# A decoder layer on eight cores: the expert sums of the feed-forward on one engine and in another order, and the scan's projections at other places

**Trace summary.** How to read it: one execution, slowest core, us unless ns; L and a number is a source line. 1 busy time by engine, 2 the same in 40 slices (tenths; PEclk the granted TensorE clock), 3 DMA queues, 4 the chain that set the end, 5 groups by cost and what they waited for, 6 DMA issues and landing times. The chain is left out here.

```text
span 961.7 us, 15744 instructions; the slowest of 8 cores (948.5 to 961.7 us)
## 1 busy us (share of the span) xinstructions
PE 851.8 (89%) x6188; PEld 514.3 (53%) x6188; DVE 599.6 (62%) x961; ACT 349.2 (36%) x626; POOL 363.5 (38%) x210
## 2 busy tenths in 40 slices
PE   3999998778888888788999999999889856999997
PEld 3777887555555543434444444444324644666664
DVE  6433300778888834826646877787415439999992
ACT  2232331343333310300256656666651332433331
POOL 3121110444554411640245579666763011212120
PEclk9999999699999999899989999999999987999999
DMA  7111100910000016370275330600009239999921
GB/s 193 64 44 44 44 1 10 276 47 25 25 25 24 25 34 175 95 188 24 76 188 188 71 65 2 132 2 2 3 18 307 123 106 326 339 345 341 356 104 44
DMA packets 30378, 108.22 MB, mean 113 GB/s; under 512 B 7456, under 2 KB 7840, under 8 KB 28256
## 3 DMA queue, kind: packets, MB, share of 16 engines
q1 hardware_dynamic: 30304, 107.21, 36.4%
HBM read 95.53 MB, written 11.67 MB: 111 GB/s over the span
## 5 line engine op out<-in xcount | busy, mean ns | idle before, releaser
L1120 DVE TENSOR_REDUCE c_neg_max<-c_ps_max 128x1 f32<-128x1024 f32 x128 | 150.1, 1215 | 65.3 <-PE c_ps_max L1359 64.6
L1271 ACT ACTIVATE c_pt<-c_ps_s 128x512 f32<-128x512 f32 x256 | 139.1, 595 | 79.0 <-PE c_ps_s L1333 67.2
L1050 POOL TENSOR_TENSOR c_pt_pair<-c_pt 128x2048 f32<-128x2048 f32 x32 | 146.0, 4572 | 41.9 <-ACT c_pt L1271 41.9
L1538 DVE SCALAR_TENSOR_TENSOR c_f_tw<-c_f_tw,f_g 128x512 f32<-128x512 f32 (+1 forms) x192 | 128.5, 730 | 0.4
L1333 PE MATMUL c_ps_s<-c_qs,c_ks 100*128 100x512 f32 x256 | 95.4, 446 | 8.0 <-ACT c_pt L1271 5.6
L1586 POOL TENSOR_TENSOR c_f_tw<-c_f_tw 128x768 f32<-128x768 f32 x16 | 32.8, 2050 | 144.6 <-ACT c_f_tw L1601 144.6
L1359 PE MATMUL c_ps_max<-c_ks,c_qs 98*128 98x512 f32 x256 | 77.8, 424 | 9.6 <-DVE c_neg_max L1120 4.8
L1333 PEld LDWEIGHTS c_ps_s<-c_qs,c_ks 100*128 100x128 f32 x256 | 44.3, 191 | 77.2 <-ACT c_pt L1271 57.4
L295 PE MATMUL t_bank<-t_xnt_hi,t_w_hi 128*128 128x512 f32 x192 | 76.5, 398 | 3.6 <-DVE kq L241 2.1
L295 PE MATMUL t_bank<-t_xnt_lo,t_w_hi 128*128 128x512 f32 x192 | 76.0, 396 | 0.0
L295 PE MATMUL t_bank<-t_xnt_hi,t_w_lo 128*128 128x512 f32 x192 | 75.9, 395 | 0.0
(11 more groups left out here) (189 smaller groups left out, 1480.5 us busy)
## 6 DMA issues: line engine op xcount, KB each, us to landing
c_f_tw<-in_tw SPq DMA_DIRECT2D x16, 3456.0 KB, 22.9
t_stage<-in_wqkv SPq DMA_DIRECT2D x12, 512.0 KB, 4.1
c_ks<-k_hi SPq DMA_DIRECT2D x8, 512.0 KB, 7.0
c_qs<-q_hi SPq DMA_DIRECT2D x16, 256.0 KB, 11.2
t_xin<-in_x SPq DMA_DIRECT2D x4, 512.0 KB, 8.5
a_xs<-in_x SPq DMA_DIRECT2D x8, 256.0 KB, 2.7
a_wo_s<-in_wo SPq DMA_DIRECT2D x8, 256.0 KB, 6.9
ahead<-in_ctx_t SPq DMA_DIRECT2D x1, 2048.0 KB, 13.7
```

The lines of the kernel that those rows point to most:

```text
L1050: pool.tensor_tensor(pt_pair[:, n % 2, :, :], pt[:, (i - 1) % 4, :, :], pt[:, i % 4, :, :], ALU.add).then_inc(pair_set, 1)
L1120: dve.tensor_reduce(neg_max[:, g % 2, u:u + 1], ps_max[u % 2][:, :, :].rearrange("p t n -> p (t n)"), AX.X, ALU.max, negate=True).then_inc ...
L1271: act.activation(pt[:, i % 4, h, :], ps_s[h % 2][:, :], ACT.Exp, scale=SCALE).then_inc(exp_set, 1)
L1538: dve.scalar_tensor_tensor(out=of[:, 0, :], in0=of[:, e + 1, :], scalar=g_s[:, e:e + 1], in1=of[:, 0, :], op0=ALU.mult, op1=ALU.add).then_ ...
```

**Timings so far.**

- time, median of 3 runs: 963.05 us (962.23 to 964.03)
- time of the profiled execution: 963.46 us
- its span, slowest of 8 cores: 961.7 us (the cores: 948.5 to 961.7)
- busy over the span: TensorE 851.8, VectorE 599.6, GpSimd 363.5, ScalarE 349.2 us
- scan, 230 to 280 us: busy in 50 us: TensorE 42.95, VectorE 41.56, GpSimd 25.92, ScalarE 18.43 us
- feed-forward, 880 to 900 us: busy in 20 us: TensorE 19.63, VectorE 20.00, ScalarE 6.86, GpSimd 3.77 us
- the same stretch: DMA engines 100% busy, 347 GB/s; granted TensorE clock 1.00
- feed-forward, 780 to 800 us: TensorE 7.06 us busy, granted clock 0.66

**Reference program.**

```python
def step(carry, xs):                     # the scan, one step per chunk of 64 tokens
    p_q = softmax(einsum('bnhd,bDhd->bnhD', qi, W_in), axis=1)
    o = einsum('bnhD,bDhd->bnhd', p_q, W_out)
    ...                                  # W_in, W_out decay and take a gradient step
o @ Wo.T                                 # "y projections"

h = relu(x @ gate_w1.T + gate_b1)        # the feed-forward
g = (h @ gate_w2.T + gate_b2).mean(axis=1)              # 8 weights per batch element
mW1 = W1 + einsum('be,efh->bfh', g, TW1)
mb1 = b1 + g @ Tb1
mW2 = W2 + einsum('be,ehf->bhf', g, TW2)
mb2 = b2 + g @ Tb2
u = gelu(einsum('bsh,bfh->bsf', x, mW1) + mb1)
out = einsum('bsf,bhf->bsh', u, mW2) + mb2
```

**Patch.** In the feed-forward VectorE sums all eight experts itself; GpSimd's pair add and ScalarE's scaling are gone. The sums of block f's W1 go by turns with those of block f-1's W2, so each W2 is finished one block later than before; the last sum of W2 is written to `w2` directly. Block 0's W1 is summed alone, and w_lo of blocks 0 and 1 is made as soon as their W1 is there. b2's sums move to the end, beside the last W2. In the scan the projections have five places in an iteration in place of four: one new place is behind `probabilities_by_row(even)`, one behind `outputs(even, c)`, and the one at the end is gone; an even and an odd iteration hold four each, before five and three.

```diff
--- before.py
+++ after.py
@@ -719,7 +719,8 @@
                 if j == NJ - 1:
                     i.then_inc(y_mm, 1)
 
-            PIECES = ((1, 2, 1, 1), (0, 1, 1, 1))
+
+            PIECES = ((1, 1, 1, 1, 0), (0, 1, 1, 1, 1))
             due = [0, 0]
 
             def projections(c, place):
@@ -745,6 +746,7 @@
                 projections(c, 1)
                 if learns(even):
                     probabilities_by_row(even)
+                projections(c, 2)
                 if learns(odd):
                     tokens_by_row(odd)
                 if exists(odd):
@@ -753,14 +755,14 @@
                     gradients(even)
                 if exists(even):
                     outputs(even, c)
+                projections(c, 3)
                 if learns(odd):
                     values_by_state(odd)
-                projections(c, 2)
+                projections(c, 4)
                 if exists(even + 2):
                     scores(even + 2)
                 if turns(c):
                     wout_transposes(c)
-                projections(c, 3)
             for n in range(due[0], TILES * NJ):
                 projection(n)
 
@@ -1488,7 +1490,6 @@
     EARLY = len(early_in)
     RING = len(ring)
     SPLIT = 3
-    SUMS = E - 1
     W1 = KT * P
     ex = ExitStack()
     with ex:
@@ -1507,16 +1508,19 @@
         g_set, g_mm = sem("g_set"), sem("g_mm")
         b1_set, b2_set, sum1_set, sum2_set = sem("b1_set"), sem("b2_set"), sem("sum1_set"), sem("sum2_set")
         w_hi_set, w_set = sem("w_hi_set"), sem("w_set")
-        scaled_set, pair_set = sem("scaled_set"), sem("pair_set")
         u_mm, u_set = sem("u_mm"), sem("u_set")
         o_mm, out_set = sem("o_mm"), sem("out_set")
         block = ex.enter_context(nc.Block())
+
+        def sums_of(blocks):
+
+            return E * blocks
 
         @block.sync
         def _(sp):
             for f in range(EARLY, FT):
                 wait(sp, w_set, f - RING + 1)
-                wait(sp, sum2_set, SUMS * (f - RING + 1))
+                wait(sp, sum2_set, sums_of(max(0, f - RING + 1)))
                 sp.dma_start(tw_s[f % RING][:, :, :], tw[f]).then_inc(tw_in[f % RING], 16)
             for k in range(OT):
                 for h in range(GPB):
@@ -1527,10 +1531,10 @@
 
         @block.vector
         def _(dve):
-            def summed(parts, experts, between=None):
-
-
-                for e in range(experts):
+            def summed(parts, experts, first_expert=0, between=None):
+
+
+                for e in range(first_expert, experts):
                     if e == 2 and between is not None:
                         weights_lo(between)
                     for of, done, first in parts:
@@ -1543,20 +1547,22 @@
                 dve.tensor_tensor(w_lo[:, f % SPLIT, :], tw_s[f % RING][:, 0, 0:W1], w_hi[:, f % SPLIT, :].bitcast(F32),
                                   ALU.subtract).then_inc(w_set, 1)
 
-            def weights(f):
-                dve.wait_ge(tw_in[f % RING], 16 * (f // RING) + 16)
-                of1, of2 = tw_s[f % RING][:, :, 0:W1], tw_s[f % RING][:, :, W1:]
-                both = (of1, sum1_set, SUMS * f), (of2, sum2_set, SUMS * f)
-                summed(both[:1] if f == 0 else both, E - 2, f - 1 if f > 1 else None)
-                dve.wait_ge(pair_set, f + 1)
-                dve.wait_ge(sum1_set, SUMS * f + E - 2)
-                dve.tensor_tensor(of1[:, 0, :], of1[:, 0, :], of1[:, E - 1, :], ALU.add).then_inc(sum1_set, 1)
-                if f == 0:
-                    summed(both[1:], E - 2, 0)
-                dve.wait_ge(sum2_set, SUMS * f + E - 2)
+            def first_part(f):
+                return tw_s[f % RING][:, :, 0:W1], sum1_set, sums_of(f)
+
+            def second_part(f):
+                return tw_s[f % RING][:, :, W1:], sum2_set, sums_of(f)
+
+            def first_weights(f):
+                summed((first_part(f),), E, E - 2)
+
+            def second_weights(f):
+                of, done, first = second_part(f)
+                summed((second_part(f),), E - 1, E - 2)
+                dve.wait_ge(done, first + E - 1)
                 wait(dve, o_mm, f - SPLIT + 1)
-                dve.tensor_tensor(w2[:, f % SPLIT, :], of2[:, 0, :], of2[:, E - 1, :], ALU.add).then_inc(sum2_set, 1)
-
+                dve.scalar_tensor_tensor(out=w2[:, f % SPLIT, :], in0=of[:, E, :], scalar=g_s[:, E - 1:E],
+                                         in1=of[:, 0, :], op0=ALU.mult, op1=ALU.add).then_inc(done, 1)
 
             dve.tensor_reduce(hsum[:, :], hs[:, :, :].rearrange("p h t -> p t h"), AX.X, ALU.add).then_inc(g_set, 1)
             dve.wait_ge(g_set, 1)
@@ -1566,11 +1572,23 @@
             dve.wait_ge(g_mm, 1)
             dve.tensor_tensor(g_s[:, :], bank[0][:, :E], gb2_s[:, :], ALU.add).then_inc(g_set, 1)
             dve.wait_ge(g_set, 3)
-            weights(0)
-            summed(((b1_s[:, :, :], b1_set, 0), (b2_s[:, :, :], b2_set, 0)), E)
+            b1_part, b2_part = (b1_s[:, :, :], b1_set, 0), (b2_s[:, :, :], b2_set, 0)
+            dve.wait_ge(tw_in[0], 16)
+            summed((first_part(0),), E - 2)
+            first_weights(0)
+            summed((b1_part,), E // 2)
+            weights_lo(0)
+            summed((b1_part,), E, E // 2)
             for f in range(1, FT):
-                weights(f)
-            weights_lo(FT - 1)
+                dve.wait_ge(tw_in[f % RING], 16 * (f // RING) + 16)
+                summed((first_part(f), second_part(f - 1)), E - 2, 0, f - 1 if f > 2 else None)
+                first_weights(f)
+                second_weights(f - 1)
+                if f == 1:
+                    weights_lo(f)
+            summed((second_part(FT - 1), b2_part), E - 2, 0, FT - 1)
+            second_weights(FT - 1)
+            summed((b2_part,), E, E - 2)
             dve.wait_ge(b2_set, E)
             for k in range(OT):
                 for h in range(GPB):
@@ -1579,30 +1597,13 @@
                     dve.scalar_tensor_tensor(out=part, in0=bank[k * GPB + h][:, :], scalar=b2_s[:, 0, k:k + 1],
                                              in1=part, op0=ALU.add, op1=ALU.add).then_inc(out_set, 1)
 
-        @block.gpsimd
-        def _(pool):
-            for f in range(FT):
-                pool.wait_ge(scaled_set, 2 * f + 2)
-                pool.tensor_tensor(tw_s[f % RING][:, E - 1, :], tw_s[f % RING][:, E - 1, :], tw_s[f % RING][:, E, :],
-                                   ALU.add).then_inc(pair_set, 1)
-
         @block.scalar
         def _(act):
             def weights_hi(f):
-                act.wait_ge(sum1_set, SUMS * (f + 1))
+                act.wait_ge(sum1_set, sums_of(f + 1))
                 wait(act, u_mm, GPB * (f - SPLIT + 1))
                 act.activation(w_hi[:, f % SPLIT, :], tw_s[f % RING][:, 0, 0:W1], ACT.Copy).then_inc(w_hi_set, 1)
 
-            def scaled(f):
-
-                act.wait_ge(tw_in[f % RING], 16 * (f // RING) + 16)
-                for e in (E - 2, E - 1):
-                    of = tw_s[f % RING][:, e + 1, :]
-                    act.activation(of, of, ACT.Copy, scale=g_s[:, e:e + 1]).then_inc(scaled_set, 1)
-
-            act.wait_ge(g_set, 3)
-            scaled(0)
-            scaled(1)
             weights_hi(0)
             act.wait_ge(b1_set, E)
             for f in range(FT):
@@ -1614,8 +1615,6 @@
                     act.wait_ge(u_mm, GPB * f + h + 1)
                     act.activation(u[:, f % 2, n], bank[4 + GPB * (f % 2) + h][:, :], ACT.Gelu_apprx_tanh,
                                    bias=b1_s[:, 0, f:f + 1]).then_inc(u_set, 1)
-                if f + 2 < FT:
-                    scaled(f + 2)
 
         @block.tensor
         def _(pe):
@@ -1634,7 +1633,7 @@
 
             def output(f):
                 pe.wait_ge(u_set, GPB * (f + 1))
-                pe.wait_ge(sum2_set, SUMS * (f + 1))
+                pe.wait_ge(sum2_set, sums_of(f + 1))
                 for k in range(OT):
                     for h in range(GPB):
                         i = pe.matmul(bank[k * GPB + h][:, :], w2[:, f % SPLIT, k * P:(k + 1) * P],
```

**Outcome.** Change in run time: -1.4%.

The changed kernel takes 0.9863 of the time of the kernel before, with a 95% interval of 0.9833 to 0.9893: 963.05 us becomes about 950 us, a gain of 10 to 16 us. The two profiled executions took 963.46 and 951.58 us. Ratios here leave out executions in which some cores ran at a lower granted clock, with which the medians over 20 runs each are 964.02 and 963.79 us, and the last two experiments, which have only such executions, are read for the scan alone.

What follows compares the result with a forecast made beforehand. VectorE was taken to set the feed-forward's pace, TensorE close behind. From 963 us, 7 us off in the feed-forward and 2 us off in the scan gave 954 us, 946 to 961 in 8 of 10 cases.

Steps and rivals of the forecast that it cites:

- VectorE's period in the feed-forward: Steady feed-forward: sixteen sums at 0.53 us plus one w_lo and a small extra, about 9.3 us a block instead of 9.48.
- sums of one part that follow each other: Feed-forward block on VectorE: two successive sums of one part add 0.2 to 0.3 us to 9.1 us.
- The steady gain: Steady feed-forward: about 0.17 us saved in each of 13 blocks, 2 us, with TensorE also at 9.3 us a block.
- The start of the feed-forward: First feed-forward blocks: W2 one block later, no GpSimd beside it; block 0 about 3 us earlier, block 1 7, block 2 5.
- The scan, forecast 2 us: Scan: a projection put ahead of TensorE's 12.4 us wait for ScalarE's evacuation gains 2 us, uncertain by 5.
- The strongest way to the other side: Feed-forward: sums stay at 0.66 us without GpSimd, 11.2 us a block, about 980 us in all; chance of slower 0.07.

Runs made afterwards that it cites:

- the last two experiments: Kernel before, only projections moved: even iterations' second one behind `probabilities_by_row(even)`, scan 189.34 us; each iteration's end one behind `outputs(even)`, scan 191.22 us.

**Why the prediction was right in its direction and range, and where a term of it was off.**

**The main cause.** The changed kernel is faster by 1.4% (0.9863, 0.9833 to 0.9893) because two stretches that VectorE paced became shorter: the feed-forward by 6.5 us (178.1 to 171.6, mean of the cores) and the scan by 5.3 us (193.8 to 188.4). In the feed-forward GpSimd's add no longer holds VectorE's sums up (9.48 to 9.32 us a block), and VectorE now does first what TensorE needs first, so that block 2 begins 4.6 us earlier. In the scan one projection in every second iteration no longer stands ahead of transposes that VectorE waits for, which is 4.6 of the 5.3 us. Each part made alone gave its stretch nearly the same time: 171.5 us for the feed-forward and 188.2 us for the scan. The forecast was 954 us, 946 to 961; the ratio gives about 950.

**VectorE's period in the feed-forward, forecast 9.3 us a block, measured 9.32.** The argument was that sixteen sums take no longer than twelve, since GpSimd's add had been holding the twelve up by about 1.6 us a block. That was shown: with the add put back beside the new order, the longest sum is 2.07 us and the period 9.48; with VectorE alone, in either order, the longest is 0.76 us and the period 9.32. The Trainium skill, "SBUF — State Buffer", section "Who interferes with whom", says that a VectorE instruction with two inputs in SBUF contends with a GpSimd instruction that reads SBUF, and that the later one blocks until the other is done. The traces agree for fifteen of the sixteen adds of a core: the add takes 1.88 us, the sum that begins 0.1 us behind it ends 0.3 us behind it, and the eight sums around it take about 1.6 us more than two stretches of four. The add of block 2 took 3.96 us itself, and the sums beside it ran at full pace. The forecast also put 0.2 to 0.3 us on sums of one part that follow each other, with no row for it; the last four sums of a block, where this happens, take 2.37 us, 0.25 more than four sums by turns (2.12).

**The steady gain, forecast 2 us, measured 1.9.** Twelve periods between blocks 2 and 14 fell from 113.8 to 111.9 us. TensorE, which the forecast put at 9.3 us a block as well, left little room for more: it is now busy for 19.96 of 20 us and does not wait for VectorE there, while VectorE is busy for 19.82.

**The start of the feed-forward, forecast 5 us, measured 4.6.** Block 0's w_lo came 2.0 us earlier (3 forecast), block 1's 6.3 (7) and block 2's 4.6 (5). The reading named the sums of W2 that VectorE did ahead of block 1's w_lo; it left out four sums of block 2, another 2.1 us (807.70 to 809.81), that stood ahead of it too and that the change also moves behind it. The order alone, with GpSimd's add kept, brought block 2 forward by 3.25 us and the stage by 3.15; VectorE alone in the old order brought the stage 2.5. Neither is the whole, and 0.9 us need both.

**The scan, forecast 2 us, measured 5.3: the term that was mis-sized.** The prediction priced it by TensorE's wait for ScalarE ahead of the token transposes (12.4 us), counting a projection put into that pause. This wait was not what paced the loop. VectorE's own wait did: VectorE stood still for 1.34 us ahead of the score gradients in every even iteration, because TensorE, working in order, did two projections of about 1 us each ahead of the transposes of probabilities that were already there. Moving the second of these behind the transposes, and nothing else, cut VectorE's wait to about 0.5 us and the loop of eleven iterations from 126.4 to 121.8 us; the full change has 121.9. Moving instead the projections at the ends of the iterations gave 125.1. TensorE's wait does not follow the loop: between 230 and 320 us, on one core of each kernel, it is 6.8 us before, 4.5 with the one projection moved, 2.3 in the full change with the same loop time, and 7.9 with the projections at the ends moved, where the loop got shorter. The row that had the answer was VectorE's wait ahead of the score gradients, 7.4 us in eight times with the releaser "issue", between 230 and 320 us: a wait with no releaser in the profile was passed over for one with a name. The forecast had called this term uncertain by 5 us; that the total fell into its range rests partly on this width and not on the mechanism.

**The rest of the scan.** From its last reciprocal to the end of its last residual add the scan is 1.5 us shorter (14.88 to 13.35), with 52 projections in place of 51 done before the last iteration, by the list of places; the stretch between the eleven iterations and that reciprocal is 0.8 us longer. With the one projection behind the transposes moved alone the end stayed at 14.88; with the projections at the ends of the iterations moved alone it took 14.21. What brings the other 0.9 us, and the 0.8 us ahead, stays open.

**The strongest way to the other side** was that the sums stay at 0.66 us each on average without GpSimd, for about 980 us. They run at 0.56: eleven from 912.22 to 918.42.

**What to carry to other kernels.**

When VectorE and GpSimd share a sum, compare VectorE's longest record with its median: if handing two of eight terms to GpSimd makes one sum on VectorE wait for GpSimd's add, VectorE can lose there what it saved. Here it saved four sums and did two adds more, 2.37 less 0.94 us, and lost 1.6 beside the add. The Trainium skill's "Perfetto Trace Analysis", section "Optimizing Scalar/DVE Operations", warns that moving work between the two might not help; here sixteen sums took 9.32 us a block and twelve with help 9.48. Filler work on an engine that works in order belongs behind the step that the pacing engine waits for, as one projection of about 1 us showed here; and at the start of a pipelined stage, first do what the next engine needs, and let the part that is used a block later run a block later.

**What the runs showed that was not expected.**

A projection moved by one place in every second iteration was worth 4.6 us of a scan of 194. Moving the end-of-iteration projections too, as the full change does, removed another visible wait (0.69 us in every even iteration) and gave next to nothing more in the loop (121.79 us without, 121.87 with); with these projections moved alone, VectorE stood still elsewhere, ahead of its maxima, for 4.3 us in place of 1.6.

It was not always VectorE that lost beside GpSimd. In block 2 of the kernel before, the eight sums ran on at full pace, in 4.31 us, and GpSimd's add among them took 3.96 us in place of 1.88; VectorE then waited 1.74 us for it. One add of the sixteen went this way on each of the eight cores; why this one did, no run shows.

```profile
810.42 4.31 DVE L1538 SCALAR_TENSOR_TENSOR c_f_tw<-c_f_tw,f_g 128x512 f32<-128x512 f32 x8
812.47 3.96 POOL L1586 TENSOR_TENSOR c_f_tw<-c_f_tw 128x768 f32<-128x768 f32 x1 [20.27 <-ACT c_f_tw L1601]
816.46 0.69 DVE L1553 TENSOR_TENSOR c_f_tw<-c_f_tw 128x512 f32<-128x512 f32 x1 [1.74 <-POOL c_f_tw L1586]
```

And sums that each wait for the one before cost more than sums that take turns: after the change block 0's eight sums of 128x512 in a row take 0.77 us each (780.23 to 786.41), and before it four of 128x256 in a row take 0.52 each (795.77 to 797.84), while a 128x512 and a 128x256 sum by turns take 1.06 us together.
